# Attention's weighted sum with v as 32-column weights: output turned, denominators by weights of ones

## The chip, the cores and the metric

One Trainium2 chip, one NeuronCore of it. The metric is the device time of one execution in microseconds (us), as a median of several runs. Engines: PE (TensorE, matrix products), DVE (VectorE), ACT (ScalarE), POOL (GpSimd), SP (SyncE, which only issues transfers here). PE writes to PSUM, eight banks of 512 float32 columns on 128 partitions; the other engines read them there.

## The reference

Everything is float32. 16 images of 3 x 96 x 96 are cut into 36 patches each, projected to 192 channels, and joined with a class token and 77 text tokens: h is 16 x 114 x 192. Then

```
h = h + attn(layernorm(h));  h = h + ffn(layernorm(h))

attn(t): qkv = t @ qkv_w.T + qkv_b + delta          # delta: 8 LoRA experts, softmax-gated per token
         12 heads of 16 channels, scale 16**-0.5
         attn = softmax(q @ k.T * scale)
         out  = (attn @ v, heads joined) @ proj_w.T + proj_b
ffn(x):  scores = sqrt(softplus(x @ gate_w)); the 2 best of 8 experts by scores + gate_bias, weights normalised
         expert(x) = (silu(min(x @ W1, 10)) * clip(x @ W3, -10, 10)) @ W2        # inner width 768
         y = shared expert(x) + the two chosen experts, weighted
```

## The kernel before

The kernel is written by hand as one program per engine, with semaphores between them (`wait_ge`, `then_inc`); each engine runs its list in order. There are four stages: the patch embedding, sixteen attention steps (one per image, `step(n)`, 114 tokens), a tail, and a loop over 36 tiles of 128 rows that runs the chosen experts.

A step on PE (L551) does: `scores` and `last_scores` (q by k, 32 rows of the array per product, L453, L463), `values` (L473), the transposes of the next image's and the last image's normed rows (L405, L414), LoRA and router products (L422, L431), the transposes of the 12 heads' probabilities in two halves (`transpose_p`, L481), then the weighted sums `weigh_v` in two halves (L489), `transpose_hg` (L438), `qk` of the next image (L445), `transpose_o` (L500) and `project` (L507). In between stand pieces of the shared expert of earlier images (`shared_in`, L523; `shared_down`, L540), as cover for waits; two of four `shared_in` calls of a pair follow on each other with one of these operations between them. A product in float32 is two instructions, each with a weight load of its own (PEld).

`weigh_v` takes a head's transposed probabilities (114 x 114) as weights and moves 17 columns of `va`: the head's 16 columns of v and one of ones, so that the 17th column of the result is the softmax denominator. The result has tokens on partitions. `attend_end` (DVE, L1039) takes 12 reciprocals per token and multiplies; PE turns the result (`transpose_o`), ACT copies it (`oT_copy`, L794), and `project` multiplies by `ow_sb`, whose row 96 of the second half holds the bias, and adds it by a row of ones in `oT`.

```
dve.wait_ge(pv_ps, n + 1)
ov = bank(0)[0:N, 0:H * VW].rearrange("p (h d) -> p h d", d=VW)
V.reciprocal(smx[n % 2][:, H:2 * H], ov[:, :, HD]).then_inc(ssum, 1)
```

DVE's order in a step is written out in its `step` (L1214): clip, gate and product of the shared expert, the norm of the image before (`norm2`, L1060), the two row maxima, the router's arithmetic for groups of images, `attend_end`, k's bias for the next image (`k_bias`, L1027), and `residual` (L1048) with its statistics. The router works on groups of 4, 4, 4, 2 and 2 images (`GROUPS`, L54): the group that ended one step ago has its logits taken, two steps ago the softplus (`softplus_a`, `softplus_b`, steps 5, 9, 13, 15), three steps ago the choice (`first_choice`, `second_choice`), the ranks (`rank` on PE, L513; `rank_copy`, L1186) and the slots (`place_rows`, L1192, in steps 6, 10, 14), four steps ago the weights (`shares`, L1173). POOL's step (L928) issues indirect transfers that scatter normed rows to expert order (`scatter_first`; `FIRST_SCATTERS`, L67, has four of them in step 15), takes 1/sqrt for both norms (`rstd_of`, L900), the root of the softplus (`square_root`, L909), and scatters the rows a second time. The next step's `scores` waits for `k_bias`, its `values` for `residual`, its transpose of the last image's rows (L418) for `norm2`.

Of the kernel before, what the change touches and what calls it, by code (L numbers as in the profile page):

```python
# [8 lines left out]
ALU = mybir.AluOpType  # L9
# [11 lines left out]
DC = D // 2  # L21
# [6 lines left out]
P = 128  # L28
# [4 lines left out]
VW = HD + 1  # L33
# [59 lines left out]
def program(nc, patches, txt, proj_w, pos_rows, add_rows, wa, bqk, bv, out_w, gate_w, consts, w1, w2, w3, w1s, w2s, w3s,  # L93
            acc, xs, emb):
    with ExitStack() as ctx:
# [50 lines left out]
        smx = [sb(f"smx{s}", [N, 2 * H]) for s in range(2)]  # L146
        o = [sb(f"o{s}", [N, D]) for s in range(2)]
        oT = [sb(f"oT{s}", [DC + 1, 2, N]) for s in range(2)]
# [44 lines left out]


        OT0 = 208
        RANK0 = OT0 + N2
        XT0, X2T0, LG0, PR0 = 0, N2, 2 * N2, 256

        def up_banks(k):

            return (2, 3) if k == ROUNDS * (PAIRS - 1) + 1 else (4, 5)

# [12 lines left out]
        s8_ps, s_ps, pT_ps, pv_ps, oT_ps, proj_ps = (sem(x) for x in ("s8_ps", "s_ps", "pT_ps", "pv_ps", "oT_ps", "proj_ps"))  # L215
# [5 lines left out]
        ssum, o_done, oT_done, h2_done = sem("ssum"), sem("o_done"), sem("oT_done"), sem("h2_done")  # L221
# [153 lines left out]
        def _(pe):  # L375
# [23 lines left out]
            def bias_row():  # L399

                for c in range(2):
                    last = mm(bank(5)[0:DC + 1, 0:D], bv_sb[:, c, :], ow_sb[0:DC, c, :], start=(c == 0), stop=(c == 1))
                last.then_inc(bvp_ps, 1)
# [85 lines left out]
            def weigh_v(n, half):  # L489

                pe.wait_ge(pT_done, 2 * n + half + 1)
                pe.wait_ge(v_done, n + 1)
                for a in range(6 * half, 6 * half + 6):
                    head = 2 * (a // 3) + a % 3 if a % 3 < 2 else 8 + a // 3
                    last = mm(bank(0)[0:N, head * VW:(head + 1) * VW], probT[:, a * N:(a + 1) * N],  # L495
                              va[n % 2][:, head, :], start=True, stop=True)
                if half == 1:
                    last.then_inc(pv_ps, 1)

            def transpose_o(n):  # L500
                pe.wait_ge(o_done, n + 1)
                for c in range(2):
                    last = nc.tensor.transpose(bank(0)[0:DC, OT0 + c * N:OT0 + (c + 1) * N], o[n % 2][:, c * DC:(c + 1) * DC],
                                               ident[0:N, 0:N])
                last.then_inc(oT_ps, 1)

            def project(n):  # L507
                pe.wait_ge(oT_done, n + 1)
                out = bank(6)[0:N, PR0:PR0 + D]
                mm(out, oT[n % 2][0:DC, 0, :], ow_sb[0:DC, 0, :], start=True, stop=False)  # L510
                mm(out, oT[n % 2][0:DC + 1, 1, :], ow_sb[0:DC + 1, 1, :], start=False, stop=True).then_inc(proj_ps, 1)

            def rank(g):  # L513
# [3 lines left out]
                for k, at in enumerate((C_TRI, C_ONE)):  # L517
                    last = mm(bank(0)[0:N, RANK0 + k * w:RANK0 + (k + 1) * w], cst[0:N, at:at + N], rt[:, PICK, 0:w],
# [21 lines left out]
            def shared_down(p, m):  # L540
                pe.wait_ge(hh_done, ROUNDS * (p + 1))
                if m == 0 and p >= 1:
                    pe.wait_ge(sum_done, 2 * p)
# [7 lines left out]
            def step(n):  # L551
# [29 lines left out]
                weigh_v(n, 0)  # L581
# [20 lines left out]
                project(n)  # L602
# [18 lines left out]
            pe.wait_ge(ones_done, 8)  # L621
# [116 lines left out]
        def _(act):  # L738
# [10 lines left out]
            def v_copy(n):  # L749
                act.wait_ge(v_ps, n + 1)  # L750
                cp(va[n % 2][:, :, 0:HD], bank(6)[0:N, 0:D].rearrange("p (h d) -> p h d", d=HD)).then_inc(v_done, 1)
# [42 lines left out]
            def oT_copy(n):  # L794
                act.wait_ge(oT_ps, n + 1)
# [689 lines left out]
```

## Time and profile before

| what | us |
| --- | --- |
| median of 3 runs | 613.21 (610.35 to 615.91) |
| the profiled execution | 607.07 |
| its span, first to last instruction | 605.2 |
| PE busy | 554.8 |
| DVE, ACT, POOL busy | 282.4, 220.7, 149.9 |

The steps run from 26.9 us (first scores) to about 300 us, the loop over tiles from about 338 us to the end. "Busy" is the time in which an engine has an instruction under way; the products of PE overlap, so its mean duration times its count is more than its busy time. PEclk is the clock that PE was granted, as a share of 2.4 GHz. In a row of a timeline stand the start, the duration of the merged instructions, engine, line, operation, output and inputs, their count, and in brackets the idle time of the engine before them with what ended it.

### The profile page before, as it was taken

What the parts mean: (1) busy time and instruction counts of PE and PEld (TensorE: products, weight loads), DVE (VectorE), ACT (ScalarE), POOL (GpSimd) and SP (SyncE); (2) the same over time, 40 slices, a digit from 0 to 9 for tenths busy, and PEclk for the clock granted to TensorE, in tenths of its full rate; (3) what the DMA queues carried; (4) which work ended last, traced back from release to release, by engine and by line L of the source; (5) the groups of instructions that cost most, each with busy time, mean ns of one, the idle gap of its engine ahead of it and who ended that gap; (6) DMA issues with size and microseconds to landing.
All of it is one profiled execution on the core that took longest, in us unless ns stands there. A gap on an engine that the chain in (4) does not pass through costs nothing.

```text
span 605.2 us, 10905 instructions
## 1 busy us (share of the span) xinstructions
PE 554.8 (92%) x3360; PEld 420.1 (69%) x3361; DVE 282.4 (47%) x871; ACT 220.7 (36%) x656; POOL 149.9 (25%) x189
## 2 busy tenths in 40 slices
PE   5598999999999999998885899999999999999993
PEld 3487778777887777776673566776666667766663
DVE  1234435666556675666667133433333344333331
ACT  1144444433444444433320233333333333333331
POOL 0000000041226222250575022222222222222222
PEclk9789878999999999999867899999999999999997
DMA  6600232331233301000923333334333433443321
GB/s 230 171 10 23 64 98 97 97 92 59 71 115 111 121 19 30 13 23 25 251 60 83 89 74 83 78 85 96 85 79 78 84 79 78 92 90 84 78 42 17
DMA packets 41191, 49.28 MB, mean 81 GB/s; under 512 B 5458, under 2 KB 32776, under 8 KB 41032
## 3 DMA queue, kind: packets, MB, share of 16 engines
q1 hardware_dynamic: 32302, 41.80, 23.7%
q0 software_dynamic: 7744, 6.40, 7.5%
q10 hardware_dynamic: 1114, 0.68, 0.4%
q8 instruction: 18, 0.29, 0.2%
q14 instruction: 13, 0.11, 0.1%
HBM read 35.78 MB, written 12.98 MB: 81 GB/s over the span
## 4 chain that ended last, share of the span: by engine, by line
PE 75%; DVE 13%; issue 3%; POOL 2%; DMA 2%; ACT 2%; SPq 1%; POOLq 0%; DVEq 0%; ACTq 0%
PE ps L661 15%; PE ps L684 12%; PE ps L669 9%; PE ps L495 6%; PE ps L545 5%; PE ps L532 5%; PE ps L675 4%; PE ps L536 4%; PE ps L449 3%; PE ps L485 3%; PE ps L394 2%; DVE rows L1063 1%; DVE ubuf L1082 1%; PE ps L510 1%; DMA cst<-in_consts 1%
## 5 line engine op out<-in xcount | busy, mean ns | idle before, releaser
L661 PE MATMUL ps<-w,xT 128*128 x288 | 104.8, 487 | 0.9 <-ACT xT L876 0.9
L969 POOL DMA_INDIRECT acc<-yout,idx x36 | 56.5, 1568 | 195.6 <-DVE meta L1378 97.5
L1366 DVE TENSOR_SCALAR ubuf<-ps 128x384 f32<-128x384 f32 x72 | 39.9, 554 | 132.1 <-PE ps L669 132.1
L684 PEld LDWEIGHTS ps<-wdn,hTs 128*128 128x128 f32 x432 | 69.2, 190 | 20.0 <-issue 20.0
L684 PE MATMUL ps<-wdn,hTs 128*128 x432 | 79.8, 335 | 0.7 <-ACT hTs L870 0.7
L870 ACT COPY hTs<-ps 128x384 f32<-128x384 f32 x72 | 34.4, 479 | 110.3 <-PE ps L675 110.3
L661 PEld LDWEIGHTS ps<-w,xT 128*128 128x128 f32 x288 | 49.2, 190 | 20.5 <-issue 1.1
L903 POOL TENSOR_TENSOR st<-st,cst 114x1 f32<-114x1 f32 x32 | 6.3, 198 | 209.6 <-DVE st L1058 140.0
L669 PE MATMUL ps<-wtail,xT 64*128 64x384 f32 x288 | 56.2, 508 | 0.0
L785 ACT ACTIVATE prob<-ps,smx 114x114 f32<-114x114 f32 x192 | 50.4, 400 | 1.2 <-DVE smx L1036 1.2
L532 PE MATMUL ps<-x2p,wsh 128*128 128x228 f32 x192 | 47.7, 372 | 0.0
L495 PEld LDWEIGHTS ps<-va,probT 114*114 114x114 f32 x384 | 42.9, 187 | 3.9 <-issue 3.4
L495 PE MATMUL ps<-va,probT 114*114 114x17 f32 x384 | 44.4, 255 | 0.1
L866 ACT ACTIVATE gbuf<-ps 128x384 f32<-128x384 f32 x72 | 35.3, 490 | 12.0 <-PE ps L669 7.2
L669 PEld LDWEIGHTS ps<-wtail,xT 64*128 64x128 f32 x288 | 24.8, 186 | 16.7 <-issue 7.5
L532 PEld LDWEIGHTS ps<-x2p,wsh 128*128 128x128 f32 x192 | 34.3, 199 | 1.5 <-issue 1.1
L536 PE MATMUL ps<-x2p,wst 64*128 64x228 f32 x192 | 32.9, 421 | 0.0
L963 POOL CAST idx<-meta 128x1 uint32 (+1 forms) x36 | 27.6, 767 | 10.7 <-DMA acc<-hsum 10.7
L791 ACT COPY probT<-ps 114x684 f32<-114x684 f32 x32 | 24.9, 778 | 13.9 <-PE ps L485 13.7
L1384 DVE TENSOR_SCALAR yout<-ps,meta 128x192 f32<-128x192 f32 x36 | 15.0, 418 | 29.5 <-PE ps L684 29.5
L1036 DVE TENSOR_REDUCE smx<-ps 114x6 f32<-114x684 f32 x32 | 26.2, 862 | 3.8 <-PE ps L469 3.8
L485 PE MATMUL ps<-cst,prob 114*114 114x114 f32 x192 | 26.0, 274 | 2.2 <-ACT prob L785 2.0
(163 smaller groups left out, 854.5 us busy)
## 6 DMA issues: line engine op xcount, KB each, us to landing
wtail<-in_w SPq DMA_DIRECT2D x72, 192.0 KB, 3.1
w<-in_w SPq DMA_DIRECT2D x16, 384.0 KB, 4.0
wdn<-in_w SPq DMA_DIRECT2D x8, 576.0 KB, 6.5
xs<-filler SPq DMA_DIRECT2D x8, 485.0 KB, 6.7
xin<-xs SPq DMA_DIRECT2D x36, 97.0 KB
w<-in_patches SPq DMA_DIRECT2D x1, 1332.0 KB, 10.9
acc<-hsum SPq DMA_DIRECT2D x12, 85.5 KB
h<-in_txt SPq DMA_DIRECT2D x15, 57.8 KB
```

Source lines behind the costliest of these rows:

```text
L485: last = nc.tensor.transpose(bank(a // 3)[0:N, (a % 3) * N:(a % 3 + 1) * N], prob[0:N, a * N:(a + 1) * N], ident[0:N, 0:N])
L495: last = mm(bank(0)[0:N, head * VW:(head + 1) * VW], probT[:, a * N:(a + 1) * N], va[n % 2][:, head, :], start=True, stop=True)
L532: mm(bank(up_banks(k)[up])[:, to], wsh[:, up * I + at:up * I + at + P], x2p[p % 2][:, 0, :], start=True, stop=False)
L536: last = mm(bank(up_banks(k)[up])[:, to], wst[part, at:at + P], x2p[p % 2][part, 1, :], start=False, stop=True)
L661: mm(ps[:, 2 * up + half, 0:HALF], xT[s][:, 0, :], w13[:, e, at:at + HALF], start=True, stop=False)
L669: mm(ps[:, 2 * up + half, 0:HALF], xT[s][part, 1, :], wtail[s][part, half * HALF:(half + 1) * HALF], start=False, stop=True).then_inc(done, 1)
L684: last = mm(ps[:, 6, 0:D], hT[half][:, k, :], wdn[:, e, kk * D:(kk + 1) * D], start=(kk == 0), stop=(kk == I // P - 1))
L785: last = nc.scalar.activation(prob[0:N, a * N:(a + 1) * N], bank(a // 3)[0:N, (a % 3) * N:(a % 3 + 1) * N], ACT.Exp, bias=smx[n % 2][:, a: ...
L866: nc.scalar.activation(gbuf[half][:, 0:HALF], ps[:, half, 0:HALF], ACT.Silu).then_inc(silu_done, 1)
L870: cp(hT[half][:, :, :].rearrange("p k n -> p (k n)"), ps[:, 4 + half, 0:HALF]).then_inc(rhT_done, 1)
L969: pool.indirect_dma_start(acc[:, :], bass.IndirectOffsetOnAxis(idx[s][:, 0:1], 0), yout[s][:, :], None, compute_op=ALU.add).then_inc(y_out ...
L1366: V.tensor_scalar(ubuf[half][:, 0:HALF], ps[:, 2 + half, 0:HALF], -LIMIT, LIMIT, ALU.max, ALU.min)\
```

## The change

- `va` gives each head 32 columns: v of an even head in the first 16, of an odd one in the last 16, zeros in the rest. `weigh_v` uses them as weights and moves the transposed probabilities (114 columns); a pair of heads accumulates into one strip of 32 partitions, `j` picks the strip. The result comes out with channels on partitions, as `project` wants it. Heads 8 to 11 have a strip each, half used.
- The denominators come from the same products with weights of ones (`sums_w`), into the next 228 columns of bank 0, once for each channel. `attend_end` takes 128 x 228 reciprocals and one product of 128 x 228, into `oT`. `transpose_o`, `oT_copy` and their semaphores go. The bias row's one comes from a spare column of ones in `va`.
- `weigh_v` is no longer split: it stands where its second half stood.
- `project` comes straight behind `qk`, ahead of the last `shared_in` piece of the step.
- The ranks of the first three groups go to bank 7; PE's wait for `rank_copied` moves from ahead of `transpose_o` to `shared_down`.
- POOL in step 15: `square_root` ahead of the four first scatters.
- `ow_sb` and `bv_sb` get 128 rows, set up on the host; DVE has more memsets at the start.

```diff
-VW = HD + 1
+VW = 2 * HD
+ONE = 3 * VW
...
-        ow_sb = sb("ow_sb", [DC + 1, 2, D])
+        ow_sb = sb("ow_sb", [P, 2, D])
-        bv_sb = sb("bv_sb", [DC, 2, DC + 1])
+        bv_sb = sb("bv_sb", [P, 2, ONE + 1])
+        sums_w = sb("sums_w", [N, 3, VW])
...
-            def weigh_v(n, half):
-                pe.wait_ge(pT_done, 2 * n + half + 1)
+            def weigh_v(n):
+                pe.wait_ge(pT_done, 2 * n + 2)
                 pe.wait_ge(v_done, n + 1)
-                for a in range(6 * half, 6 * half + 6):
-                    head = 2 * (a // 3) + a % 3 if a % 3 < 2 else 8 + a // 3
-                    last = mm(bank(0)[0:N, head * VW:(head + 1) * VW], probT[:, a * N:(a + 1) * N],
-                              va[n % 2][:, head, :], start=True, stop=True)
-                if half == 1:
-                    last.then_inc(pv_ps, 1)
-
-            def transpose_o(n):
...
+                for slot, heads_ in ((0, 2), (1, 1)):
+                    for k in range(2):
+                        to = (2 * k + slot) * N
+                        for i in range(heads_):
+                            for j in range(NJ):
+                                a, head = 3 * j + i + 2 * slot, 2 * j + i if slot == 0 else 8 + j
+                                last = mm(bank(0)[32 * j:32 * j + VW, to:to + N],
+                                          sums_w[:, i + 2 * slot, :] if k else va[n % 2][:, head, :],
+                                          probT[:, a * N:(a + 1) * N], start=(i == 0), stop=(i == heads_ - 1))
+                last.then_inc(pv_ps, 1)
...
-                mm(out, oT[n % 2][0:DC, 0, :], ow_sb[0:DC, 0, :], start=True, stop=False)
-                mm(out, oT[n % 2][0:DC + 1, 1, :], ow_sb[0:DC + 1, 1, :], start=False, stop=True).then_inc(proj_ps, 1)
+                for c in range(2):
+                    last = mm(out, oT[n % 2][:, c, :], ow_sb[:, c, :], start=(c == 0), stop=(c == 1))
+                last.then_inc(proj_ps, 1)
...
                 transpose_p(n, 1)
-                weigh_v(n, 0)
...
-                weigh_v(n, 1)
+                weigh_v(n)
                 if n + 1 < B:
                     qk(n + 1)
-                if n - 3 in LAST_OF:
-                    pe.wait_ge(rank_copied, LAST_OF[n - 3] + 1)
-                transpose_o(n)
+                project(n)
                 if shared and odd:
                     shared_in(p, 2, 1)
                 elif shared:
                     shared_in(p, 1, 0)
-                project(n)
...
             def step(n):
                 out = FIRST_SCATTERS.get(n, ())
-                for m in out:
-                    group_placed(m)
-                    scatter_first(m)
+                if n < B - 1:
+                    for m in out:
+                        group_placed(m)
+                        scatter_first(m)
                 if n + 2 < B:
                     rstd_of(n + 2, mv1, 8, rstd1)
                 if n - 2 in LAST_OF:
                     square_root(LAST_OF[n - 2])
+                if n == B - 1:
+                    for m in out:
+                        group_placed(m)
+                        scatter_first(m)
                 rstd_of(n, mv2, 12, rstd2)
...
-                ov = bank(0)[0:N, 0:H * VW].rearrange("p (h d) -> p h d", d=VW)
-                V.reciprocal(smx[n % 2][:, H:2 * H], ov[:, :, HD]).then_inc(ssum, 1)
+                V.reciprocal(osum[:, :], bank(0)[:, N2:2 * N2]).then_inc(ssum, 1)
                 dve.wait_ge(ssum, n + 1)
-                V.tensor_tensor(o[n % 2][:, :].rearrange("p (h d) -> p h d", d=HD), ov[:, :, 0:HD],
-                                smx[n % 2][:, H:2 * H].unsqueeze(2).broadcast_to([N, H, HD]), ALU.mult).then_inc(o_done, 1)
+                V.tensor_tensor(oT[n % 2][:, :, :].rearrange("p c n -> p (c n)"), bank(0)[:, 0:N2], osum[:, :],
+                                ALU.mult).then_inc(oT_done, 1)
```

## Rows read from the trace of the kernel before

**Rows 1.** The page, busy time of PE: us, share, instructions.
```profile
PE 554.8 (92%) x3360; PEld 420.1 (69%) x3361; DVE 282.4 (47%) x871; ACT 220.7 (36%) x656; POOL 149.9 (25%) x189
```

**Rows 2.** Timeline from 190 to 228 us: step 9 into 10.
```profile
192.58 1.37 PE L495 MATMUL ps<-va,probT 114*114 114x17 f32 x12
193.80 1.57 PE L449 MATMUL ps<-xT,wa_sb 128*128 128x114 f32 x12
193.99 0.23 DVE L1043 RECIPROCAL smx<-ps 114x12 f32<-114x12 f32 x1 [2.26 <-PE ps L495]
...
195.21 0.36 PE L503 MATMUL ps<-cst,o 114*96 114x114 f32 x2
...
195.40 0.95 PE L532 MATMUL ps<-x2p,wsh 128*128 128x228 f32 x4
...
196.87 0.58 PE L510 MATMUL ps<-ow_sb,oT 96*114 96x192 f32 x2
...
197.71 0.66 PE L459 MATMUL ps<-kT,qT 32*114 32x228 f32 x8
...
199.13 0.66 PE L469 MATMUL ps<-kT,qT 32*114 32x114 f32 x8
...
199.71 0.42 PE L410 MATMUL ps<-cst,xh 114*128 114x114 f32 x2
...
200.49 0.41 PE L418 MATMUL ps<-cst,rows 114*128 114x114 f32 x2 [0.36 <-DVE rows L1063]
...
201.03 1.56 PE L545 MATMUL ps<-wdns,wtail 128*114 128x192 f32 x8
...
206.51 1.28 PE L495 MATMUL ps<-va,probT 114*114 114x17 f32 x12
...
207.64 0.29 PE L443 MATMUL ps<-cst,xh 114*128 114x114 f32 x1
```

**Rows 3.** Groups by form, PE and DVE: busy us, mean ns, idle before.
```profile
L459 PE MATMUL ps<-kT,qT 32*114 32x228 f32 x128 | 11.0, 413 | 2.3 <-DVE run L1303 2.3
...
L1043 DVE RECIPROCAL smx<-ps 114x12 f32<-114x12 f32 x16 | 3.7, 233 | 29.8 <-PE ps L495 29.4
...
L1134 DVE RECIPROCAL rt<-rt 114x32 f32<-114x32 f32 x3 | 1.1, 353 | 0.1
```

**Rows 4.** Timeline of PE, step 9, from 184 to 194 us.
```profile
189.22 1.28 PE L495 MATMUL ps<-va,probT 114*114 114x17 f32 x12
190.95 0.32 PE L443 MATMUL ps<-cst,xh 114*128 114x114 f32 x1 [0.45 <-DVE xh L1014]
```

**Rows 5.** Timeline from 190 to 228 us: step 10 into 11.
```profile
210.86 1.57 PE L449 MATMUL ps<-xT,wa_sb 128*128 128x114 f32 x12
...
211.32 0.36 DVE L1045 TENSOR_TENSOR o<-ps,smx 114x192 f32<-114x192 f32 x1
...
216.10 0.91 PE L478 MATMUL ps<-wa_sb,xT 128*114 128x192 f32 x4 [0.68 <-DVE hsum L1053]
```

**Rows 6.** Timeline from 283 to 318 us: POOL and DVE in step 15.
```profile
291.38 1.12 POOL L916 DMA_INDIRECT xs<-rows,slot  x1 [3.26 <-DVE w2nd L1184]
...
292.80 1.12 POOL L916 DMA_INDIRECT xs<-rows,slot  x1 [0.30 <-issue]
...
294.67 0.18 DVE L1148 SCALAR_TENSOR_TENSOR rt<-rt 114x16 f32<-114x16 f32 x1
...
296.78 2.95 POOL L912 TENSOR_TENSOR rt<-rt,cst 114x16 f32<-114x16 f32 x1
...
299.77 0.18 DVE L1162 TENSOR_TENSOR rt<-rt,cst 114x16 f32<-114x16 f32 x1 [1.85 <-POOL rt L912]
...
303.46 0.19 POOL L903 TENSOR_TENSOR st<-st,cst 114x1 f32<-114x1 f32 x1 [3.73 <-DVE st L1058]
```

**Rows 7.** Timeline from 0 to 11 us: DVE's first wait.
```profile
8.57 0.36 DVE L992 TENSOR_TENSOR wdn<-wdn 111x192 f32<-111x192 f32 x1 [6.64 <-DMA wdn<-in_add_rows]
```

**Rows 8.** Busy time, 84 to 94 us: us, PE, PEld, DVE, ACT, POOL, PEclk, DMA, GB/s.
```profile
84.00:94.00 10.00, 10.00 (x45) 8.80 (x45) 1.50 (x4) 1.06 (x4) 0.00 (x0) 0.51 0.01 2
```

More of the change, by code:

```diff
@@ L145, in program @@
         va = [sb(f"va{s}", [N, H, VW]) for s in range(2)]
-        smx = [sb(f"smx{s}", [N, 2 * H]) for s in range(2)]
-        o = [sb(f"o{s}", [N, D]) for s in range(2)]
-        oT = [sb(f"oT{s}", [DC + 1, 2, N]) for s in range(2)]
+        smx = [sb(f"smx{s}", [N, H]) for s in range(2)]
+        oT = [sb(f"oT{s}", [P, 2, N]) for s in range(2)]
+        osum = sb("osum", [P, N2])
         x2p = [sb(f"x2p{s}", [P, 2, N2]) for s in range(2)]
@@ L401, in bias_row @@
                 for c in range(2):
-                    last = mm(bank(5)[0:DC + 1, 0:D], bv_sb[:, c, :], ow_sb[0:DC, c, :], start=(c == 0), stop=(c == 1))
+                    last = mm(bank(5)[0:ONE + 1, 0:D], bv_sb[:, c, :], ow_sb[:, c, :], start=(c == 0), stop=(c == 1))
                 last.then_inc(bvp_ps, 1)
@@ L541, in shared_down @@
                 pe.wait_ge(hh_done, ROUNDS * (p + 1))
+                for g in range(len(GROUPS) - 2):
+                    if sum(GROUPS[g]) + 3 == 2 * p + FIRST + 3 and m:
+                        pe.wait_ge(rank_copied, g + 1)
                 if m == 0 and p >= 1:
@@ L620, in _ @@
             qk(0)
-            pe.wait_ge(ones_done, 8)
+            pe.wait_ge(ones_done, 2 * H + 11)
             pe.wait_ge(ow_done, 1)
@@ L987, in _ @@
             for s in range(2):
-                V.memset(oT[s][DC:DC + 1, 1, :], 1.0).then_inc(ones_done, 1)
-                V.memset(va[s][:, :, HD:VW], 1.0).then_inc(ones_done, 1)
+                for a in range(H // 2):
+                    V.memset(va[s][:, 2 * a, HD:VW], 0.0).then_inc(ones_done, 1)
+                    first = 1 if a == H // 2 - 1 else 0
+                    V.memset(va[s][:, 2 * a + 1, first:HD], 0.0).then_inc(ones_done, 1)
+                V.memset(va[s][:, H - 1, 0:1], 1.0).then_inc(ones_done, 1)
                 V.memset(xh[s][:, D:2 * P], 0.0).then_inc(ones_done, 1)
+            for k, (a, b) in enumerate(((0, HD), (HD, VW), (0, VW))):
+                V.memset(sums_w[:, k, a:b], 1.0).then_inc(ones_done, 1)
+            V.memset(sums_w[:, 0, HD:VW], 0.0).then_inc(ones_done, 1)
+            V.memset(sums_w[:, 1, 0:HD], 0.0).then_inc(ones_done, 1)
             dve.wait_ge(pos_in, 32)
@@ L1295, in _ @@
             dve.wait_ge(bvp_ps, 1)
-            V.tensor_tensor(ow_sb[DC:DC + 1, 1, :], bank(5)[DC:DC + 1, 0:D], ow_sb[DC:DC + 1, 1, :], ALU.add).then_inc(ow_done, 1)
+            V.tensor_tensor(ow_sb[ONE:ONE + 1, 1, :], bank(5)[ONE:ONE + 1, 0:D], ow_sb[ONE:ONE + 1, 1, :], ALU.add).then_inc(ow_done, 1)
             norm1(1)
@@ L1442 @@
     bqk = np.stack([*bias[0:VOFF].reshape(3, P), of_head == 0, of_head == 1], axis=1).astype(f32)
-    bv = np.zeros((DC, 2, DC + 1), f32)
-    bv[:, :, DC] = bias[VOFF:].reshape(2, DC).T
-    out_w = np.zeros((DC + 1, 2, D), f32)
-    for c in range(2):
-        out_w[0:DC, c] = a["L0_attn_proj_w"].T[c * DC:(c + 1) * DC]
-    out_w[DC, 1] = a["L0_attn_proj_b"]
+    where = np.arange(D)
+    where[P:] = P + np.concatenate([VW * j + HD * (j % 2) + np.arange(HD) for j in range(NJ)])
+    bv, out_w = np.zeros((2 * P, ONE + 1), f32), np.zeros((2 * P, D), f32)
+    bv[where, ONE] = bias[VOFF:]
+    out_w[where] = a["L0_attn_proj_w"].T
+    out_w[P + ONE] = a["L0_attn_proj_b"]
+    bv, out_w = (m.reshape(2, P, -1).transpose(1, 0, 2) for m in (bv, out_w))
     gate_w = np.zeros((2 * P, E), f32)
```

29 lines of the change are left out of this document (12 added, 17 removed).

## The prediction, made before the changed kernel was run

> **What bounds the kernel now.** I read the page first: PE is busy for 92% of the span, and the other engines much less [rows 1]. So the time is PE's: its own work, its waits and its clock. The expert loop fills the second half and the change does not touch it, nor does the end of the chain change there; the sixteen attention steps, from 27 to 300 us, and the stretch between them and the loop are what can move. Next I read the timeline of one step to the next, since each step repeats it [rows 2]. The reader is to see there a PE that hardly stops: the second half of `weigh_v` from 192.58, `qk` from 193.80, `transpose_o` 195.21, a piece of the shared expert 195.40, the projection 196.87, the next scores 197.71. VectorE's two operations behind `weigh_v` (0.23 us, and the 0.36 of L1045) run beside `qk`. PE stops once, 0.36 us before L418, for the normed rows of the step before: the chain projection, residual, statistics, POOL, norm ends last there.
>
> The time that I sum against is the profiled execution's 607.07 us (span 605.2, 1.9 around it). The median of the three runs is 613.21, 6.1 above; I carry the difference over whole.
>
> **weigh_v.** Before, 24 instructions of 17 columns in two halves: 1.22 us (192.58 to 193.80) and 1.13 us (206.51 to 207.64), 2.35 together, twelve products each time at a pitch of 0.10; with 17 columns to move I put the pitch down to the 114-column weight loads [rows 2]. After, 12 heads times two products (v and ones) times two passes are 48 instructions, each with 114 columns moving and 32 columns of weights. The trace has no product on 32 columns of the array. Bounds: four at once, as products on 32 or 64 rows do: L469 has 8 instructions of 114 columns, two at once, and takes 0.58 us (199.13 to 199.71), that is four rounds of 0.10 and 0.18 for the change of shape. Twelve rounds of four are then 1.20 + 0.18 = 1.4 us. One after the other it is 48 x 0.10 + 0.18 = 5.0 us. I take 1.4: on this engine products on separate strips of rows do run together (eight of L459 last 0.41 each, 3.3 us, and start and end within 0.66) [rows 2, 3]. A gain of 0.95 us in each of 16 steps, 15.2 us.
>
> The Trainium skill ("TensorE: Matmul & The Clock Gate", Part 3, on packing small matmuls) speaks against this: it says a weight load overlaps running products only where the row group differs, and here all four strips share all rows. It gives a speedup of 2.38 for three column strips on the same page. This case's trace already departs from the first rule for full-width products, whose loads can't all stand between them: PEld is busy for 69% of the span and PE for 92% [rows 1]. What that rule would give here is a rival below.
>
> The first half was also cover. In steps 5, 9 and 13 the softplus runs on VectorE and `transpose_hg` waits for it: it starts at 190.95, 0.45 us late, although `weigh_v`'s first half stands ahead of it since 189.22 [rows 4]. Taken away, PE waits there as long; hence 3 x 1.13 = 3.4 us come back. In the other steps that input was ready 1.2 us or more ahead of PE, just enough. Net: -15.2 + 3.4 = -11.8.
>
> **From weigh_v to the next scores.** Before 3.91 us (193.80 to 197.71). After, with W the end of `weigh_v`: VectorE starts 0.19 later as now; its reciprocal has 228 elements a row instead of 12. Two rows price it: 12 elements 0.233, 32 elements 0.353, 6.0 ns each, so 0.233 + 216 x 0.006 = 1.53 us [rows 3]. Were it 0.36 us, as other VectorE work of that width nearly is, the wait below would vanish, 0.8 us a step less; were PSUM dearer, 0.1 more: I take the slope. The product over 228 columns instead of 192 lies between L1045's 0.36 and, in proportion, 0.42: 0.40. With 0.08 of semaphores the projection can start at W + 2.2. `qk` covers 1.4; PE waits 0.8. `transpose_o` (0.2), its copy on ScalarE and one wait for it go; projection 0.65, the piece 1.47 (195.40 to 196.87): scores at W + 4.3, +0.4 in 13 steps, 5.2 us. The change of shape that leaves after the new `weigh_v` is in its 0.18; the projection now needs none, so that count stays. Steps 0 and 1 have no piece and were waiting for the oT copy: there the k biases decide, +0.1 each. The k biases otherwise end by W + 3.7 even behind a shared product, ahead of the scores.
>
> In steps 6, 10 and 14 VectorE has the rank copy, product, k biases and `place_rows` between attend_end and the residual. In step 10 that is 4.42 us from the end of o (211.68) to the start of values (216.10), which already waits 0.7 us for it [rows 5]. o now ends at W + 2.14 and not W + 0.82; values start at W + 6.56 instead of W + 5.24 (W was 210.86), 1.3 and not 0.4 later: 3 x 0.92 = 2.8 us more. Together +8.2.
>
> **What the earlier projection brings.** It gives the chain to the norm 1.47 us of piece as cover. The norm then ends 0.2 us ahead of PE or level with it, and the 0.36 us before L418 go; in even steps PE saves as much at L545 (201.03), where it waits for a shared product queued behind the norm. But VectorE is late again after steps 6, 10, 14. So 11 steps x 0.36 = -4.0. Next late is ScalarE's exponentials in odd steps, which PE then meets within 0.15 us.
>
> **Root and scatters in step 15.** Before, POOL issues four scatters (from 291.38, 1.42 each with what lies between), then the root at 296.78, 2.95 us, though its input was ready at 294.85; VectorE waits 1.85 us for it [rows 6]. After, the root runs 295.0 to 298.0 and VectorE finds it ready behind the reciprocal. But the scatters now come behind it: 298.0 + 4 x 1.42 = 303.7, and only then POOL norms image 15, whose statistics it got at 303.46 before. So step 15's own gain of 0.95 stops here and 0.1 is lost: +1.05. The later second scatters (four, issue only) end about 312, when the last root's input is ready.
>
> **Start.** 27 more memsets of some 0.1 to 0.2 us, under the 6.64 us in which VectorE waits for its first DMA [rows 7]; 128 for 96 rows of `ow_sb`, `bv_sb`: 0.1 at most. Nothing.
>
> Sum: -11.8 + 8.2 - 4.0 + 1.05 = -6.6 us.
>
> **The clock.** In step 3, from 84 to 94 us, the granted clock was 0.51, the 1.2 GHz level, with PE busy throughout [rows 8]; before it PE had transposes, a wait and 17-column products. Ten us at half the rate are 5 at the full one: up to 5.0 lost. The new step has neither those products nor as long a stretch of low work. I can't show from a row that the clock then stays up; bounds 0 and -5.0; I take half, -2.5, as both are as near. Total -9.1: 598.0 for the profiled time, 604.1 for the median.
>
> **Rivals.** (A, chance 0.28) The clock falls as before, or the sum is some 2 us rich: -6.6 or less: 606.6 to 612. For it: dips that depend on where an execution stands; the waits of 0.8 us that I add. Then the change can't be told from none (a measurement here tells about 1%, 6.1 us).
> (B, 0.11) Weight loads of the four strips can't run under products. A 114-column load is 0.10, 32 columns in proportion 0.028; a round is 4 x 0.028 + 0.10 = 0.21, twelve 2.5, with 0.18 2.7 us: 1.3 more than my 1.4, x 16 = +20.8, total +11.7: 625. From 2.0 us for `weigh_v` on (+9.6 over 16 steps), there is no gain left.
> The Trainium skill's rule quoted above is this rival's mechanism.
> (C, 0.11) The strips don't run together at all: 5.0 us, +57.6 on my total, +48.5: 662. Against B and C: the row strips' overlap; for them: no row on column strips, and the other operand must now be read four times at once.
> Forecast 0.50, which holds the cases from 597 to 606.
>
> Faster by over 1%: 0.50; within: 0.28; slower: B and C, 0.22. Range 597 to 626: it holds A, B and the clock's bounds; C and a cheap reciprocal (-12 more) are left out.
>
> **What would show it.** In the profile after: 48 products per step in about 1.4 us with starts in fours; a reciprocal of 1.5 us and a projection that waits 0.8 us for VectorE; no wait before L418's successor in most steps, 1.7 us of wait before `transpose_hg` in steps 5, 9, 13 and 1.6 us before values in 7, 11, 15; POOL's norm of image 15 right behind four scatters; a clock near 1 in step 3. `weigh_v` over 2 us, or a reciprocal under 1, breaks the sum.

## The result, and the profile after

The changed kernel takes 588.83 us (median of 4 runs, 586.33 to 592.36), the kernel before in the same job 611.78 (607.73 to 615.91): a ratio of 0.9667, with a 95% interval of 0.9622 to 0.9712 (the two medians alone divide to 0.9625; here and below the ratio is the one that goes with the interval). The forecast was 604.1 with a range from 597 to 626: right in its sign, wrong in size, and the range does not hold the time. The profiled execution took 592.36 us (span 590.1), against 607.07 and 605.2. Each profile is one draw: before's was faster than any of its four timed runs, after's the slowest of its four, so the spans differ by 15.1 us and the medians by 22.9.

The page's line for PE, of the kernel after; it answers to [rows 1]:

```profile
PE 530.9 (90%) x3712; PEld 396.3 (67%) x3713; DVE 304.7 (52%) x898; ACT 214.1 (36%) x640; POOL 150.6 (26%) x189
```

PE has 352 more instructions and is busy 24 us less: 24 more in each of 16 steps, less the transposes of o.

The timeline of the kernel after, from step 9's last stretch into step 11 (start, duration, engine, line, operation, count, idle before and its end). It answers to [rows 2, 5]:

```profile
177.03 0.32 PE L452 MATMUL ps<-cst,xh 114*128 114x114 f32 x1 [1.55 <-DVE xh L1027]
...
178.65 0.60 PE L508 MATMUL ps<-probT,va 114*32 114x114 f32 x16
...
179.07 0.57 PE L508 MATMUL ps<-probT,sums_w 114*32 114x114 f32 x16
...
179.46 0.38 PE L508 MATMUL ps<-probT,va 114*32 114x114 f32 x8
...
179.65 0.38 PE L508 MATMUL ps<-probT,sums_w 114*32 114x114 f32 x8
...
179.96 1.59 PE L458 MATMUL ps<-xT,wa_sb 128*128 128x114 f32 x12
180.10 1.58 DVE L1055 RECIPROCAL osum<-ps 128x228 f32<-128x228 f32 x1 [2.30 <-PE ps L508]
...
181.72 0.40 DVE L1057 TENSOR_TENSOR oT<-ps,osum 128x228 f32<-128x228 f32 x1
...
182.16 0.91 PE L517 MATMUL ps<-ow_sb,oT 128*114 128x192 f32 x4 [0.61 <-DVE oT L1057]
...
184.36 0.66 PE L468 MATMUL ps<-kT,qT 32*114 32x228 f32 x8
...
186.37 0.41 PE L419 MATMUL ps<-cst,xh 114*128 114x114 f32 x2
...
186.62 0.36 PE L427 MATMUL ps<-cst,rows 114*128 114x114 f32 x2
...
186.81 1.53 PE L555 MATMUL ps<-wdns,wtail 128*114 128x192 f32 x8
```

The reader is to see four things. The 48 products of `weigh_v` lie between 178.65 and 179.96: 1.31 us. One by one, the trace has them start in fours, 7 ns apart within a four, and a new four every 0.097 us. The reciprocal lasts 1.58, and PE waits 0.61 for it ahead of the projection. From the end of `weigh_v` to the next scores it is 4.40 (before 3.91). And the transposes of the last image's rows (L427) follow L419 after 0.25 us with no wait, where L418 came 0.78 after L410 in [rows 2].

The start, which the forecast priced at nothing. SyncE's issues (SPq), PE's bias product (L402, then L411: it forms a bias row from `ow_sb` and `bv_sb`) and the first scores, first of the kernel before, then of the kernel after:

```profile
4.19 8.39 SPq L282 DMA_DIRECT2D bv_sb<-in_bv  x1
...
20.48 0.89 PE L402 MATMUL ps<-ow_sb,bv_sb 96*97 96x192 f32 x4 [3.53 <-DMA bv_sb<-in_bv]
...
26.92 0.74 PE L459 MATMUL ps<-kT,qT 32*114 32x228 f32 x4 [2.34 <-DVE run L1303]
```

```profile
4.47 0.97 SPq L291 DMA_DIRECT2D bv_sb<-in_bv  x1
...
16.53 0.81 PE L411 MATMUL ps<-ow_sb,bv_sb 128*97 128x192 f32 x4
...
20.97 1.12 PE L468 MATMUL ps<-kT,qT 32*114 32x228 f32 x8 [1.53 <-DVE run L1315]
```

Issuing one transfer held SyncE's queue for 8.39 us before and 0.97 after; PE waited 3.53 us for its data and no longer does; the first scores come 5.95 us earlier. That wait of PE is not what ended last ahead of the scores. The chain of work that ended last (start, us, what) runs through SyncE's later issues and a transfer of constants, again before and then after:

```profile
16.22 2.04 SPq L262
...
18.96 1.38 SPq L262
...
20.39 6.15 DMA cst<-in_consts
```

```profile
14.68 0.47 SPq L271
...
15.85 0.48 SPq L271
...
16.38 4.20 DMA cst<-in_consts
```

The constants land at 26.53 before and at 20.59 after, and the first scores follow them by 0.4. Three issues of text rows (L262, then L271) take 1.10, 2.04 and 1.38 before and 0.44, 0.47 and 0.48 after, 3.1 less; the constants' own transfer takes 1.95 less; and the chain reaches these issues 0.9 earlier. Without that transfer PE's wait would still have held the scores until about 25.7, an estimate: VectorE is through with the work behind it at 25.36, and its three copies ahead of the scores take 0.3.

The 15.1 us between the spans split thus, by the starts of the scores of each step: start -5.95; steps 0 to 14 -11.6 (256.2 to 244.6, from the first scores to those of step 15); from scores of step 15 to the end +2.5 (322.1 to 324.6). The loop over tiles, from its first product to the end, is 267.2 us in both.

The clock, in the windows 82 to 94, 106 to 120 and 133 to 144 us (us, busy time of PE, PEld, DVE, ACT, POOL, PEclk, DMA share, GB/s), before and then after:

```profile
82.00:94.00 12.00, 11.57 (x55) 10.15 (x56) 2.78 (x8) 2.97 (x10) 0.21 (x1) 0.57 0.02 5
106.00:120.00 14.00, 13.68 (x103) 10.81 (x103) 8.79 (x24) 6.38 (x25) 1.15 (x4) 1.00 0.33 103
133.00:144.00 11.00, 10.97 (x87) 9.82 (x88) 7.23 (x28) 6.42 (x21) 0.79 (x2) 1.00 0.37 125
```

```profile
82.00:94.00 12.00, 11.39 (x124) 9.73 (x124) 7.82 (x18) 7.03 (x24) 0.74 (x2) 1.00 0.31 111
106.00:120.00 14.00, 13.38 (x125) 10.59 (x126) 9.68 (x25) 4.32 (x16) 5.69 (x3) 0.88 0.29 85
133.00:144.00 11.00, 11.00 (x49) 9.19 (x48) 6.74 (x24) 5.58 (x19) 3.10 (x5) 0.53 0.44 142
```

Step 3's fall of [rows 8] is gone (that step 20.97 us before, 14.88 after), but one is there in step 7 (21.56 us instead of 17.22) and a short one in step 5 (19.02 instead of 17.04). This is one draw: two more profiles of the same steps (the repetition and the kernel with the old order on POOL, both below) have a fall of 3.4 us in step 3, which then lasts 16.3 and 16.2 us. The four profiles of kernels that have the step of before have one of 10.2 to 13.7 us in step 3, the ten with the changed step one of 3.4 us or none.

### The profile page after: what moved, and what is told of

It is laid out like the page before. It is cut to its first block, busy times and chain, and to the rows that moved or that the text cites. A ratio compares the mean times of both kernels' runs of the same rounds, so it can differ in the third digit from the quotient of the medians.

```text
span 590.1 us, 11604 instructions
## 1 busy us (share of the span) xinstructions
PE 530.9 (90%) x3712; PEld 396.3 (67%) x3713; DVE 304.7 (52%) x898; ACT 214.1 (36%) x640; POOL 150.6 (26%) x189
## 4 chain that ended last, share of the span: by engine, by line
PE 76%; DVE 13%; issue 4%; DMA 2%; ACT 2%; POOL 1%; SPq 1%; POOLq 0%; DVEq 0%; ACTq 0%
PE ps L667 16%; PE ps L690 13%; PE ps L675 9%; PE ps L539 5%; PE ps L555 5%; DVE osum L1055 4%; PE ps L543 4%; PE ps L681 4%; PE ps L508 3%; PE ps L494 3%; PE ps L487 2%; PE ps L517 2%; PE ps L478 1%; PE ps L403 1%; PE ps L468 1%
## 5 line engine op out<-in xcount | busy, mean ns | idle before, releaser
L539 PE MATMUL ps<-x2p,wsh 128*128 128x228 f32 x192 | 49.0, 380 | 0.0
L1055 DVE RECIPROCAL osum<-ps 128x228 f32<-128x228 f32 x16 | 25.3, 1583 | 24.1 <-PE ps L508 23.4
L539 PEld LDWEIGHTS ps<-x2p,wsh 128*128 128x128 f32 x192 | 35.5, 201 | 1.8 <-issue 1.1
L797 ACT COPY probT<-ps 114x684 f32<-114x684 f32 x32 | 24.9, 779 | 15.3 <-PE ps L494 15.2
L806 ACT ACTIVATE gbuf<-ps 128x456 f32<-128x456 f32 x24 | 13.5, 562 | 46.5 <-PE ps L543 38.8
```

The lines of the kernel that those rows point to most:

```text
L539: mm(bank(up_banks(k)[up])[:, to], wsh[:, up * I + at:up * I + at + P], x2p[p % 2][:, 0, :], start=True, stop=False)
L1055: V.reciprocal(osum[:, :], bank(0)[:, N2:2 * N2]).then_inc(ssum, 1)
```

## The experiments

A "period" below is the time from one step's scores to the next one's, in a profile. Where the granted clock stayed at 1.00 it was before 16.65 in steps 4 and 8, 17.05 in 9 and 13, 17.05 in 10 and 14, 17.23 in 11; after 15.18, 17.08, 15.72 and 17.49.

### The start: 128 rows alone

Two kernels, both the one before with padding only; the second leaves `bv_sb` as it was.

```diff
-        ow_sb = sb("ow_sb", [DC + 1, 2, D])
+        ow_sb = sb("ow_sb", [P, 2, D])
...
-        bv_sb = sb("bv_sb", [DC, 2, DC + 1])      # first kernel only
+        bv_sb = sb("bv_sb", [P, 2, DC + 1])       # first kernel only
...
-    out_w = np.zeros((DC + 1, 2, D), f32)
+    out_w = np.zeros((P, 2, D), f32)
```

> The kernel before with ow_sb and bv_sb (and their arrays in memory) filled up to 128 rows, nothing else. Theory 1: the transfers of 97 and 96 rows hold up SP's queue at the start (its issue of bv_sb lasts 8.4 us before, 1.0 after the change), so the first scores come about 6 us earlier, at 21 us instead of 26.9, and the whole is 5 to 6 us shorter: ratio 0.990 to the kernel before. Theory 2: the early start of the profile after is an accident of that execution or has another cause: first scores near 27 us, ratio 1.000.

> The kernel before with ow_sb alone padded to 128 rows, bv_sb left at 96. Theory 1 (it is the 97-row transfer of ow_sb, already under way, that holds SyncE's issue of bv_sb for 8.39 us): the issue falls below 1 us and the first scores come at 21 to 22 us rather than 26.9, ratio 0.985 to 0.992. Theory 2 (it is the 96-row transfer of bv_sb itself): issue 8 us, first scores at about 27 us, ratio 1.00.

Measured: 604.64 us, ratio 0.9878 (0.9814 to 0.9942), first scores at 21.49; with `ow_sb` alone 601.74, ratio 0.9855 (0.9774 to 0.9936), first scores at 20.77. Step 0 is shorter too, 13.50 instead of 16.33 us in both, for the fall of the clock from 22.1 to 35.8 us is not there. In the first one's profile longer falls in steps 2 and 3 (17.1 and 13.7 us; before 3.4 and 10.2) take the gain away again, and its span is 606.4. Of the second one, the timeline:

```profile
3.83 0.43 SPq L282 DMA_DIRECT2D ow_sb<-in_out_w  x1
4.31 1.11 SPq L282 DMA_DIRECT2D bv_sb<-in_bv  x1
...
16.76 0.81 PE L402 MATMUL ps<-ow_sb,bv_sb 96*97 96x192 f32 x4
...
20.77 0.66 PE L459 MATMUL ps<-kT,qT 32*114 32x228 f32 x8 [1.10 <-DVE run L1303]
```

`bv_sb` still has 96 rows, and its issue takes 1.11 instead of 8.39. So what held the queue was the transfer ahead of it, `ow_sb` with 97 rows. The packets in the trace show how: in the kernel before 97 packets of 1536 bytes, the size of a row of `ow_sb`, start strictly one after another, one every 0.063 us from 13.67 to 19.67; padded, the 128 packets of that size start within 3.5 us (10.71 to 14.21), several close together. Of `bv_sb`'s 96 packets before, 90 start by 13.92 and the last six at 19.74 to 19.91, right behind `ow_sb`'s last; that is what PE waits for. Padding `ow_sb` to 128, one edit outside the attention step, is worth 1.2 to 1.5% (the intervals go from 0.6 to 2.3): more than a third of the whole gain.

### The place of the projection

One kernel is the changed one with the projection back at the end of the step; the other is the kernel before with the projection ahead of the last piece.

```diff
                 if n + 1 < B:
                     qk(n + 1)
-                project(n)
                 if shared and odd:
                     shared_in(p, 2, 1)
                 elif shared:
                     shared_in(p, 1, 0)
+                project(n)
```

> The changed kernel with project(n) put back behind the last shared_in piece. Theory 1: the piece then covers the reciprocal (from the end of weigh_v to the next scores 3.7 us instead of 4.40, -0.7 a step), but the norm's chain is late again (0.9 us in even steps, 0.5 in odd ones): about nothing in sum, ratio 0.967 +- 0.004 to the kernel before, as the changed kernel. Theory 2: the projection's place is what carries the gain: 8 us or more slower than the changed kernel, ratio 0.98 or above.

> The kernel before with project(n) straight behind transpose_o(n), ahead of the last shared_in piece. Theory 1: PE waits for the copy of oT (from the end of weigh_v to the next scores 4.3 us instead of 3.91), but the waits ahead of L418 and L545 go (0.9 us in even, 0.5 in odd steps): 3 us shorter, ratio 0.995. Theory 2: the chain of the norm is not what held PE there: 5 us longer, ratio 1.008.

Measured: 592.31, ratio 0.9707 (0.9644 to 0.977), and 607.0, ratio 0.9962 (0.9922 to 1.0001). In the first kernel the periods are 15.50 in steps 4, 8 and 12 and 16.86 in steps 9 and 13; PE waits again for the norm (the line is from step 10):

```profile
189.79 0.42 PE L427 MATMUL ps<-cst,rows 114*128 114x114 f32 x2 [0.36 <-DVE rows L1075]
```

In the second the period of steps 4, 8 and 12 falls from 16.65 to 16.25, and of steps 9 and 13 from 17.05 to 17.00: the transposes (0.25 instead of 0.78) and the piece behind them (2.21 instead of 2.58) give back 0.90, and the wait for o's copy and what follows take 0.49 (4.40 instead of 3.91 from the end of `weigh_v` to scores). So the early projection gives an even step 0.90 us gross and about 0.4 net; in steps 9 and 13 it gives 0.54 gross, and its price takes 0.49 of that again (PE's wait for the transposed hg stays at 0.45). In the changed kernel, where the piece behind it had covered the reciprocal, it costs 0.58 to 0.67 and gives 0.90 and 0.45: even steps gain 0.3, steps 9 and 13 lose 0.2. Its worth by itself, 0.0 to 0.8% in the interval, isn't told from nothing.

### The reciprocal over 228 columns

The denominators are left out here: a copy stands in place of the reciprocal, so that the output lacks the softmax's division.

```diff
-                V.reciprocal(osum[:, :], bank(0)[:, N2:2 * N2]).then_inc(ssum, 1)
+                V.tensor_copy(osum[:, :], bank(0)[:, N2:2 * N2]).then_inc(ssum, 1)
```

> The changed kernel with a plain copy of the 228 sums in place of their reciprocal (the softmax denominators are left out of the computation, the product multiplies by the sums). Theory 1: VectorE's 1.58 us becomes 0.4, the projection's wait of 0.8 us goes in 15 steps and the wait of values in steps 7, 11, 15 shrinks by some 1.2: 12 to 14 us less than the changed kernel, ratio 0.945. Theory 2: the waits are hidden by or move to k's biases or ScalarE: less than 5 us gained, ratio 0.96.

Measured: 572.33, ratio 0.9385 (0.9326 to 0.9445). Groups by form (busy us, mean ns, idle before), of the changed kernel and of this one:

```profile
L1055 DVE RECIPROCAL osum<-ps 128x228 f32<-128x228 f32 x16 | 25.3, 1583 | 24.1 <-PE ps L508 23.4
...
L517 PE MATMUL ps<-ow_sb,oT 128*114 128x192 f32 x64 | 14.5, 349 | 11.3 <-DVE oT L1057 11.3
```

```profile
L517 PE MATMUL ps<-ow_sb,oT 128*114 128x192 f32 x64 | 13.1, 328 | 0.9 <-DVE oT L1057 0.9
...
L1055 DVE COPY osum<-ps 128x228 f32<-128x228 f32 x16 | 6.3, 396 | 22.1 <-PE ps L508 21.5
```

PE's wait ahead of the projection falls from 11.3 us to 0.9, and the period of an even step from 15.18 to 14.31. The periods of steps 9, 13, 6, 10 and 14 lose 0.87 us as well, that of step 11 1.18. That makes some 14 of the 15.1 us by which steps 0 to 14 are shorter in its profile; the rest comes from falls of the clock that differ. In ratios the reciprocal of 228 elements costs 2.8% of the kernel before, against a copy.

### The order of the strips

```diff
-                        for i in range(heads_):
-                            for j in range(NJ):
+                        for j in range(NJ):
+                            for i in range(heads_):
```

> The changed kernel with weigh_v's loops over j and i swapped: products that follow on each other go to the same strip of 32 columns wherever a pair of heads shares one; the computation is the same. Theory 1: the 1.31 us of weigh_v come from four neighbouring products on four different strips; with neighbours on one strip they run after each other, weigh_v takes 2 us or more and the whole is 10 us or more slower than the changed kernel. Theory 2: PE sorts them itself or 32-column products are quick anyway: weigh_v stays at 1.3 us and the time at about 589.

One run: 590.31 us. The products of one strip now stand next to each other, and yet:

```profile
192.21 0.62 PE L508 MATMUL ps<-probT,va 114*32 114x114 f32 x16
192.63 0.61 PE L508 MATMUL ps<-probT,sums_w 114*32 114x114 f32 x16
193.02 0.41 PE L508 MATMUL ps<-probT,va 114*32 114x114 f32 x8
193.21 0.42 PE L508 MATMUL ps<-probT,sums_w 114*32 114x114 f32 x8
193.56 1.59 PE L458 MATMUL ps<-xT,wa_sb 128*128 128x114 f32 x12
```

1.35 us for the 48, against 1.31, and again four products in every 0.097 us. The order in which the program lists the strips hardly matters.

### Root and scatters of step 15

The changed kernel with the old order on POOL, four scatters ahead of the root.

```diff
-                if n < B - 1:
-                    for m in out:
-                        group_placed(m)
-                        scatter_first(m)
+                for m in out:
+                    group_placed(m)
+                    scatter_first(m)
...
-                if n == B - 1:
-                    for m in out:
-                        group_placed(m)
-                        scatter_first(m)
```

> The changed kernel with POOL's order in step 15 as before (four scatters, then the root). Theory 1: the root moved ahead gains 1.5 us for the choice and loses as much where the norm of image 15 stands behind the scatters (it starts 2.0 us after its statistics in the changed kernel): within 1 us of the changed kernel, ratio 0.967 +- 0.003. Theory 2: the reordering is worth the wait for the root, some 2 us: ratio 0.970 or more.

Measured: 587.78, ratio 0.9565 (0.9508 to 0.9621). The timeline of the changed kernel in step 15 shows what the new order does; it answers to [rows 6]:

```profile
279.24 3.26 POOL L913 TENSOR_TENSOR rt<-rt,cst 114x16 f32<-114x16 f32 x1 [8.21 <-DVE rt L1160]
...
282.54 0.18 DVE L1174 TENSOR_TENSOR rt<-rt,cst 114x16 f32<-114x16 f32 x1 [0.16 <-POOL rt L913]
282.74 1.18 POOL L917 DMA_INDIRECT xs<-rows,slot  x1 [0.24 <-issue]
...
286.03 0.18 DVE L1070 BATCH_NORM_AGGREGATE st<-st 114x2 f32<-114x6 f32 x1
...
288.21 0.20 POOL L904 TENSOR_TENSOR st<-st,cst 114x1 f32<-114x1 f32 x1
...
289.09 0.60 DVE L1075 TENSOR_SCALAR rows<-hsum,st 114x192 f32<-114x192 f32 x2 [2.36 <-POOL st L907]
```

VectorE's wait for the root falls from 1.85 to 0.16, and the statistics of image 15, ready at 286.21, wait 2.0 us for the scatters. In the profile with the old order the normed rows of image 15 come 22.9 us behind the scores of step 15, with the new one 23.5 (23.3 in the repetition below): 0.4 to 0.6 later. The reordering gives nothing; whether it costs the whole 1% between the ratios isn't shown, for the two intervals just miss each other, that of the repetition overlaps with both, and the same program's time from scores of step 15 to the first tile product was 57.4 us in one profile and 55.1 in the next.

### Denominators first, and hg late

Two edits of the changed kernel. In the first the weights of ones go ahead of v (which then writes to bank 1), so that VectorE begins its reciprocal while PE still multiplies by v. In the second the transposed hg of the next image stands just ahead of `weigh_v`, behind two pieces of the shared expert, and has their cover back.

```diff
-                for slot, heads_ in ((0, 2), (1, 1)):
-                    for k in range(2):
-                        to = (2 * k + slot) * N
+                for k in (1, 0):
+                    for slot, heads_ in ((0, 2), (1, 1)):
+                        to = (2 + slot) * N
...
-                last.then_inc(pv_ps, 1)
+                    last.then_inc(sums_ps if k else pv_ps, 1)
```

```diff
-                if n + 1 < B:
-                    transpose_hg(n + 1)
                 if shared and odd:
                     shared_in(p, 2, 0)
                 elif shared:
                     shared_in(p, 0, 1)
...
+                if n + 1 < B:
+                    transpose_hg(n + 1)
                 weigh_v(n)
```

> The changed kernel with the 24 products of ones (48 before, now both slots first) ahead of the 24 of v, the result of v in bank 1, and the reciprocal started behind the sums alone, so that it runs beside the products of v. Theory 1: the reciprocal is what PE waits for behind qk: that wait shrinks by 0.6 us in odd steps and some 0.3 in even ones, where the shared gate keeps VectorE until then, 6 to 8 us in all: ratio 0.955. Theory 2: the wait moves to k's biases or the residual: less than 3 us, ratio 0.963 or more.

> The changed kernel with transpose_hg(n+1) behind the shared_in piece (and the rank) instead of ahead of it. Theory 1: the 1.7 us that PE waits for the gated rows in steps 5, 9 and 13 are covered by the piece but for some 0.3: 4 us in all, ratio 0.960. Theory 2: the wait moves to qk, which needs the copy of these rows: nothing gained, ratio 0.967.

Measured: 587.15, ratio 0.9565 (0.9523 to 0.9607), and 584.14, ratio 0.9559 (0.9497 to 0.9622). Neither ratio can be told from the 0.9565 of the kernel with the old order on POOL, whose steps 0 to 14 are those of the changed kernel and which ran on the same chip; the medians don't show what either edit is worth, the periods do. Denominators first: periods 14.95 (steps 4, 8 and 12), 16.55 (9 and 13), 15.20 (6, 10 and 14), that is 0.2 to 0.5 less, but in its profile the clock fell in steps 7 and 11 (21.03 and 21.33 us). Hg late: 15.70 instead of 17.08 in steps 9 and 13, where the wait of 1.55 was, and 15.32 instead of 15.18 in steps 4, 8 and 12; in its profile the clock stayed at 1.00 from 9.6 to 255 us, in step 7 (124.1 to 141.8 us there) too. The window holds the second half of it:

```profile
131.00:152.00 21.00, 20.36 (x204) 16.71 (x207) 13.86 (x42) 11.12 (x37) 6.32 (x10) 1.00 0.36 113
```

Of the changed kernel, whose step 7 lies from 130.5 to 152.1, the same window has

```profile
131.00:152.00 21.00, 18.87 (x143) 15.43 (x137) 12.52 (x41) 7.18 (x23) 3.10 (x5) 0.76 0.24 75
```

### The edits together, and the changed kernel again

The first of these three is the changed kernel repeated. The second has both edits above and in step 15 the order root, two scatters, norm, two scatters; the text on record says that hg goes behind `weigh_v`, but it stands just ahead of it, as above. The third also moves `place_rows` of a chosen group into the next step:

```diff
                 if shared is not None:
+                    place_rows(shared)
+                    if sum(GROUPS[shared]) == B - TAIL:
+                        V.tensor_copy(ftab[:, :], run[0:1, :]).then_inc(fill_from, 1)
                     shares(shared)
...
-                if chosen is not None:
-                    place_rows(chosen)
-                    if sum(GROUPS[chosen]) == B - TAIL:
-                        V.tensor_copy(ftab[:, :], run[0:1, :]).then_inc(fill_from, 1)
```

> The changed kernel once more, on the chip of the next three, so that they are compared with it on one chip. Both theories: 583 to 592 us, a ratio of 0.962 to 0.971 to the kernel before. If TensorE's half rate in steps 5 and 7 (106.0 to 109.4 and 133.3 to 143.6 us of the first profile) belongs to the program, it shows again within a few us of these places; if it is chance, the places differ.

> The changed kernel with three edits that each gained alone or may have: denominators ahead of v products, the transposed hg of the next step behind weigh_v rather than ahead of it, and in step 15 root, two scatters, root of the norm, two scatters. Theory 1 (the gains are on one path and add): sums first takes 0.2 to 0.5 us from the path query to projection in most steps (-4 us), hg late keeps the clock up as in its own run (-4 to -8), the order of step 15 brings the first tile product from 57.4 us behind scores of step 15 to about 55 (-2.5): 571 to 578 us, ratio 0.935 to 0.947. Theory 2 (what is gained goes into another fall of the clock, or the wait moves to the next late input): 583 us or more, ratio 0.955 or over.

> The previous kernel with GpSimd's place_rows of a chosen group moved from behind the step's hg work into the next step, ahead of its shares. Theory 1 (values' wait of 1.5 to 1.6 us in steps 7 and 11 comes from place_rows being ahead of hg on its queue): scores to values falls from about 2.2 to 1.3 us there, -1.5 to -3 us in all, 569 to 576 us. Theory 2 (the wait only moves to the shares of the next step): steps 8 and 12 grow by as much and the time is the previous kernel's within 0.5%.

Measured: 591.0, ratio 0.9656 (0.9584 to 0.9727); 582.29, ratio 0.9484 (0.9414 to 0.9554); 577.96, ratio 0.9445 (0.9388 to 0.9501). `place_rows` is VectorE's work, not GpSimd's as the text says.

The repetition confirms the ratio, and its clock falls in step 7 again, from 134.9 us for 10.2 (21.87 us), while the short fall in step 5 is not there. With three edits the period is 15.18 in steps 9 and 13, where the two gains add (17.08 less 0.53 less 1.38). In steps 4, 8 and 12 they don't: 15.26 is more than the changed kernel's 15.18, with a wait of 0.55 us for o ahead of the projection where the denominators alone had left 0.38, and in 6, 10 and 14 it is 15.66, where they alone had brought 15.20. And the clock fell for 10.2 us in each of steps 7 and 11 (21.37 and 21.90 us; windows around both are below); the second fall costs 4 to 5 us, so the outcome, 4 us above the first theory's range and just under the second's, belongs to neither. The new order of step 15 brings the normed rows of image 15 at 21.6 us behind the scores of step 15 instead of 23.5, but the first tile product at 55.6, within the 55.1 to 57.4 of the changed kernel.

```profile
123.00:145.00 22.00, 20.40 (x157) 16.02 (x153) 13.45 (x46) 7.61 (x24) 3.27 (x6) 0.77 0.23 72
188.00:210.00 22.00, 19.34 (x144) 15.64 (x145) 13.05 (x45) 6.98 (x23) 4.27 (x7) 0.77 0.05 14
```

The third kernel takes away the wait of values in steps 7, 11 and 15 (0.59 us from scores to values; with three edits 2.18, 2.47 and 2.23), and part of it comes back in the same step, not in the next: the rows now stand ahead of the gate's maximum, ScalarE waits 2.0 us for that and takes its copies of the probabilities only behind it, and PE stops further on. (That the one brings the other is read from the order of the rows; the profile names nothing that PE waits for.)

```profile
135.69 0.15 DVE L1024 TENSOR_REDUCE st<-ps 114x1 f32<-114x8 f32 x1
...
135.88 0.27 ACT L772 ACTIVATE st<-ps,st 114x8 f32<-114x8 f32 x1 [2.02 <-DVE st L1024]
...
137.01 1.01 PE L539 MATMUL ps<-x2p,wsh 128*128 128x228 f32 x4 [1.68 <-issue]
```

The clock fell for 3.4 us in each of these steps (18.42 and 18.39 us). So the wait moved, though not into steps 8 and 12 as the second theory had it, and the time is 2 us above the first theory's range. The third kernel is the fastest with the right output, 5.5% below the kernel before, and 2.2% below the changed one (0.9445 over 0.9656); from the second its interval doesn't part it.

## Why the prediction was wrong, point by point

**weigh_v, right.** 1.31 us for the 48 products against a forecast of 1.4 (1.35 strip by strip): products on four column strips run together, in fours as the forecast asked. The argument by analogy with strips of rows held. The Trainium skill ("TensorE: Matmul & The Clock Gate", Part 3, on packing small matmuls), which would have had weight loads overlap only where the row group differs, would make it 2.7 us by the estimate from rows under rival B; the trace disagrees with 1.31, and with weight loads of four strips that start 7 ns apart while the four products before them still run. Rivals B and C are out.

**The lost cover, right.** PE waits 1.55 us for hg in step 9 (1.91 in step 5), and the period of steps 9 and 13 stays at 17.08; hg late brings 15.70.

**From weigh_v to scores, right.** The slope of two small reciprocals gave 1.53 us, the measured mean is 1.58; the product 0.40 (395 ns); scores at +4.40 instead of +4.3. Values in steps 7 and 11 are 0.85 later (2.18 instead of 1.33), forecast 0.92.

**The start, the step that failed most.** "128 for 96 rows of `ow_sb`, `bv_sb`: 0.1 at most. Nothing." I priced the longer transfer by its bytes, and not by what the queue did with the short one: -5.95 us in the profile, -1.2 to -1.5% by itself. The rows were there to be read: an issue of 8.39 us behind neighbours of 0.3 to 0.4, issues of 1.10, 2.04 and 1.38 us on the chain that ends at the first scores, and 2.34 us for which PE waits at its end. I had read the first wait of VectorE and not the last one ahead of the scores.

**What the earlier projection brings, mis-sized.** Forecast "11 steps x 0.36 = -4.0". In an even step two waits went, not one: the transposes 0.53 and L545's piece 0.37, 0.90 together; in steps 9 and 13 0.48. Over steps 4, 6 and 8 to 14, where neither profile shows a fall of the clock, the forecast's terms sum to -4.7 us and the profiles to -8.5 (152.9 to 144.4); this term makes nearly all of the difference, 3.8. I had written that PE saves "as much at L545" in even steps, and then multiplied by one of the two.

**Root and scatters, right in its mechanism.** The forecast was that the norm of image 15 comes behind four scatters and the step loses 0.1 net and the expected gain; the statistics wait 2.0 us.

**The clock, right in part.** Step 3's fall went in the profile, as the forecast asked for, and shrank to 3.4 us in two more profiles of the same steps; another came in step 7 in all three, which the forecast did not foresee. In the two profiles of before and after PE is at half rate for 51.2 and 47.8 us between the start and the loop: 1.7 us of full rate, near the 2.5 forecast by size, but by luck: the sum of falls elsewhere.

**The step from a profile to a median.** I carried the 6.1 us between before's profiled execution and its median over whole; in this job before's median was 4.7 above its profiled execution, and after's 3.5 below. These 8.2 us lie between the two ways of reading the result, and are a matter of which executions were profiled. Of the 15.3 us by which the forecast of 604.1 missed the median, 9.6 come in at this step (6.1 added, where 3.5 were to be taken off) and 5.6 from the forecast of the profiled execution (598.0 against 592.4).

Together, in the profiles: forecast -9.1, measured -15.1 (spans). The start alone is the 6.0 between them. Steps 0 to 14 were forecast at -10.1 and came at -11.6: the projection's 3.8 of surplus, less what the falls in steps 5 and 7 took. Step 15 and what follows was forecast at +1.0 (-0.95 for `weigh_v`, +0.92 for values, +1.05 for the root) and came at +2.5, within what the repetition of the same program shows from one profile to the next.

What stays open is the clock. Nine profiles of changed kernels have the wait ahead of values in step 7 (1.86 to 2.62 us from scores to values); in eight of them the clock falls 0.3 to 2.6 us behind it, for 3.4 or 10.2 us. In the ninth, with hg late, it doesn't, and in step 11 the same wait stands in all nine with a fall in two. In the tenth, with `place_rows` moved, the wait is gone, PE stops for 1.7 us further on, and the clock falls 1.1 to 1.4 us behind that in both steps. So a wait goes ahead of the falls but doesn't decide them, and no run here shows what does. Nor was it tried whether the reordering of step 15 costs anything in the median of many more runs.

## What to carry to other kernels

Ahead of every sum read the issue durations of the start, and follow the chain that ends at the first instruction of the steady part: one row that is ten times its neighbours is a price that an unrelated edit may remove, as the padding from 97 rows to 128 did here. Compare a small gain with a run on the same chip, and by periods in which the clock did not fall, for the clock alone moved steps by 1 to 4 us. When a move frees an engine ahead of several waits, count each wait in each kind of step. And when a denominator is computed once per channel to save a transpose, the reciprocal is the price; put its input first.

## What the runs showed of the hardware

- The issue of a 96-row transfer took 8.39 us (8.32 in the other kernel that leaves it so, the one of before with the projection first) behind one of 97 rows (145.5 KB), and 1.11 behind one of 128 rows (192 KB). The larger transfer is the cheaper one: the 97 row packets start one after another over 6.0 us, the 128 within 3.5. With 128 rows ahead, the waiting transfer's own rows made no difference that shows (1.11 at 96 rows, 0.55 to 1.15 at 128). Other row counts than 97 and 128 were not tried.
- Products of 114 columns on four column strips of 32: 48 in 1.31 us; four start within 20 ns, and a new four every 0.097 us (strip by strip within 40 ns, as often, 1.35 in all), where one product of 17 columns on 114 columns of weights did every 0.10. Their weight loads start in the same fours, beside the products.
- VectorE's reciprocal of 128 x 228 from PSUM takes 1583 ns where a copy or a product of that shape takes 396 and 395: 6.25 ns an element of a row (1583 less 233, over 216), where 12 and 32 elements in [rows 3] gave 6.0.
- The granted clock fell to 0.50, the 1.2 GHz level, for 3.4 to 13.7 us (once 17.1) inside steps 2 to 14. From step 3 on each of these falls, in all the profiles, began between 0.2 us ahead of and 2.6 us behind the end of a wait of PE of 1.1 to 2.0 us; 32 of the 55 such waits had no fall beside them (in steps 9 and 13 none had).
